# Four-layer graph network on one core: arrays stored by partition, layer 1's weights loaded apart, zero products during the first loads

## Chip, core and metric

The kernel runs on 1 core of one Trainium2 chip, in float32 throughout. The metric is the device time of one execution in microseconds. TensorE is called PE here, VectorE DVE, ScalarE ACT, GpSimd POOL and SyncE SP. SP and ACT start the transfers between HBM and the on-chip memory; these run on the core's 16 DMA engines.

## What is computed

Sixteen graphs (B = 16) of 500 nodes with 128 features each pass four residual blocks, each on relu(layernorm(x)). Block 0 has seven layers; blocks 1 to 3 run once.

```python
# block 0, seven layers; adj gets a diagonal of ones first
q = x @ W_attn[l].T + b_attn[l]
s = (sigmoid(einsum('bid,bjd->bij', q, x)) + 1e-5 * eye) * adj
s = s / sum(s, axis=-1)
x = relu(relu((s @ x) @ W0[l].T + b0[l]) @ W1[l].T + b1[l]) + x0
# after layer 6: x @ Wf.T + bf
# block 1: graph attention (masked softmax over adj, then @ h, @ W)
# block 2: five groups among the first 25 nodes, two normalised graph convolutions each
# block 3: x + relu(adj @ h @ W_rel + b_rel + h @ W_root)
```

## The kernel before

Each graph's 500 nodes are cut into C = 4 chunks of P = 125, one node to a partition. Two graphs run side by side (LANES = 2), in PAIRS = 8 pairs. In a pair the seven layers of both graphs alternate: 14 steps of `half(p, k)`, and step n = 14 p + k is called item n. So items 0, 2, 4, ... of the first pair are layers 0, 1, 2, ... of graph 0, and items 1, 3, 5, ... those of graph 1. The order on each engine is written out by hand, one program per engine, coupled by semaphores; an instruction that waits holds everything behind it on its engine.

One item has on PE: `q_product` (L426, xT with wqT of the layer), `z_product` (L434, eight products with w0T), `logits` (L445, four chunks, each one 125x500 product), `y_sum` (L455, 16 products S x zaug), `y_transpose` (L464) and `second_linear` (L471). In float32 each product shows as two MATMUL instructions. ACT turns the logits into S by a sigmoid (L1141), DVE multiplies S by the transposed adjacency adjT, one `mask` per chunk (L1564), and `y_sum` of item n is issued after `q_product` of item n + 1. The next item's `q_product` needs the `x_add` of its own graph (L1586).

At the start DVE computes the statistics of graph 0's input (`input_stats`, L1445 to L1463), POOL the inverse deviation (`inverse_std`, L988), DVE the normalised rows (`ln_rows`, L1473), PE transposes them (`input_transpose`, L478), ACT writes xT (L1169). Then the same for graph 1; DVE has both ahead of every mask, and PE has `input_transpose(1)` behind the logits of item 0. POOL sets the diagonal of adjT to 1 by four affine_select instructions a graph (`set_diagonal`, L978) and adds bf_rows to X (`add_final_bias`, L999). The masks of an item of layer 0 wait for that diagonal.

On SP the first loads stand in this order: X(0), wqT and w0T of layer 0, adjT(0) (L864), w1T of layer 0 and the biases (L906), adjT(1), then `layer_loads` (L909: layers 1 to 6 of the three weights, wfT, bf_rows, all on one semaphore), then `const_loads` (L911). ACT loads ident, bq and X(1). `q_product` of item 2, the first one of layer 1, waits for all of `layer_loads`. X, adj and adjT lie in HBM as (graph, node, column), so one graph's load has four runs for each partition, of 512 B for X and the output and of 2000 B for the adjacencies. On the chip each partition holds its four chunks one behind the other. The last outputs go out in two full stores (L899) and four half stores of two chunks each (L957, L960, and L1436 on ACT).

Of the kernel before, what the change touches and what calls it, by code (L numbers as in the profile page):

```python
# [16 lines left out]
F32 = mybir.dt.float32  # L17
# [4 lines left out]
B, N, D = 16, 500, 128  # L22
LAYERS = 7
C, P = 4, 125
LANES = 2
# [16 lines left out]
def build(nc, t, out):  # L42

    ctx = ExitStack()
    with ctx:
        def sb(name, shape):
            return ctx.enter_context(nc.sbuf_tensor(name, shape, F32))

        def sem(name):
            return ctx.enter_context(nc.semaphore(name))  # L50
# [3 lines left out]
        wqT = sb("wqT", [D, LAYERS, D])  # L54
        w0T = sb("w0T", [D, LAYERS, D])
        w1T = sb("w1T", [D, LAYERS, D])
# [27 lines left out]
        adjT = [[sb(f"adjT{a}_{i}", [P + 1, C, N]) for i in range(2)] for a in range(LANES)]  # L84
# [15 lines left out]
        LN_IN, LN_ATT, LN_OUT, LN_HID = range(4)  # L100
# [13 lines left out]
        E = [sb(f"E{a}", [P, N]) for a in range(LANES)]  # L114
# [44 lines left out]
        M = ctx.enter_context(nc.psum_tensor("M", [128, 512], F32))  # L159
# [21 lines left out]
        def when_emptied(eng, key):  # L181
            bank, i = fill_of[key]
            eng.wait_ge(emptied[bank], i + 1)
# [4 lines left out]
        def y_out(c):  # L188
# [1 line left out]
            return Y[0:P, c // 2, (c % 2) * (D + 1):(c % 2 + 1) * (D + 1)]  # L190

        start_loaded, first_loaded, layers_loaded, consts_loaded = (
            sem("start_loaded"), sem("first_loaded"), sem("layers_loaded"), sem("consts_loaded"))
        x_loaded = [sem(f"x_loaded{a}") for a in range(LANES)]
        adjT_loaded = [sem(f"adjT_loaded{a}") for a in range(LANES)]
        adjN_loaded = [sem(f"adjN_loaded{a}") for a in range(LANES)]
# [9 lines left out]
        var_ready = [sem(f"var_ready{s}") for s in range(4)]  # L207
# [30 lines left out]
        start_loads = [(ident[:], t["ident"]), (bq[:], t["bq"]), (wqT[:, 0], t["wqT"][:, 0]),  # L238
                       (w0T[:, 0], t["w0T"][:, 0])]
        first_loads = [(w1T[:, 0], t["w1T"][:, 0]), (b0[:], t["b0"]), (b1[:], t["b1"])]  # L240
        layer_loads = [(wqT[:, 1:], t["wqT"][:, 1:]), (w0T[:, 1:], t["w0T"][:, 1:]),
                       (w1T[:, 1:], t["w1T"][:, 1:]),
                       (wfT[:], t["wfT"]), (bf_rows[:], t["bf_rows"])]
        const_loads = [
            (adj25, t["adj25"]), (eye, t["eye"]), (gmask, t["gmask"]),
# [12 lines left out]
        first_value = 16 * len(first_loads)  # L258
        layers_value = 16 * len(layer_loads)
        consts_value = 16 * len(const_loads)  # L260
        x_rows = t["x"].rearrange("b (c p) d -> b p c d", p=P)
        adjT_rows = t["adjT"].rearrange("b (c p) n -> b p c n", p=P)
        adjN_rows = t["adj"].rearrange("b (c p) n -> b p c n", p=P)
        out_rows = out.rearrange("b (c p) d -> b p c d", p=P)

        LAST = PAIRS - 1
        TAIL = PAIRS
# [11 lines left out]
        def chunk(c, width=P):  # L279
            return slice(c * width, (c + 1) * width)  # L280

        def item(m, l):

            return STEPS * (m // LANES) + LANES * l + m % LANES

        def batch_of(n):
            return LANES * (n // STEPS) + n % LANES

        def layer_of(n):
            return n % STEPS // LANES  # L290

        def x_of(n):
            m = batch_of(n)
            return xT[m % LANES][m // LANES % 2]
# [6 lines left out]
        def ln_set(s, m):  # L301

            return m % LANES + (LANES if m // LANES == LAST and ln_sets(s) > LANES else 0)
# [9 lines left out]
        def norm_event(m):  # L313

            return {HEADS: B - 1, B - 1: B}.get(m, m)

        def columns_of(m):
            return slice(rows_of(m)[0], C)
# [72 lines left out]
        with nc.Block() as block:  # L391

            @block.tensor
            def _(pe):
                mm, tp = nc.tensor.matmul, nc.tensor.transpose
# [17 lines left out]
                def fills_bank(ins, key):  # L413
                    ins.then_inc(filled[fill_of[key][0]], 1)

                def q_product(n):
                    l, m = layer_of(n), batch_of(n)
                    if n == LANES:
                        pe.wait_ge(layers_loaded, layers_value)
                    if l == 0:  # L420
                        when_emptied(pe, ("xT", m))
                        if n >= 2:
                            pe.wait_ge(uT_ready, n - 1)
                    else:
                        pe.wait_ge(x_ready, n - 1)
                    mm(M[:, 0:N], wqT[:, l, :], x_of(n)[:], start=True, stop=True)\  # L426
                        .then_inc(q_done, 1)
# [46 lines left out]
                def input_transpose(m, bank):  # L474
                    to = fill(("xT", m), bank)
                    pe.wait_ge(xn_ready[LN_IN], m + 1)
                    for c in range(C):
                        ins = tp(to[:, chunk(c)], xn[LN_IN][:, c, :], ident[0:P, 0:P])  # L478
                    fills_bank(ins, ("xT", m))
# [192 lines left out]
                def half(p, k):  # L672
# [90 lines left out]
                    if p == 0 and k == 12:  # L763
# [4 lines left out]
                                     stop=True)  # L768
                        fills_bank(ins, ("wa",))

                pe.wait_ge(start_loaded, start_value)
                input_transpose(0, "TR")
                for p in range(PAIRS):
# [3 lines left out]
                n, m0, m1 = ITEMS - 1, B - 2, B - 1  # L777
# [74 lines left out]
            def _(sp):  # L852
# [5 lines left out]
                def load_adjT(m):  # L858
                    a, p = m % LANES, m // LANES
                    if p >= 2:  # L860
                        sp.wait_ge(S_ready, C * item(m - 2 * LANES, LAYERS - 1) + C)
                    if p >= 1:
                        sp.wait_ge(adjT_loaded[a], 16 * p)
                    sp.dma_start(adjT[a][p % 2][0:P], adjT_rows[m]).then_inc(adjT_loaded[a], 16)  # L864
# [40 lines left out]
                for to, src in first_loads:  # L905
                    sp.dma_start(to, src).then_inc(first_loaded, 16)  # L906
                load_adjT(1)
                for to, src in layer_loads:
                    sp.dma_start(to, src).then_inc(layers_loaded, 16)  # L909
                for to, src in const_loads:  # L910
# [55 lines left out]
            def _(pool):  # L966
# [5 lines left out]
                def set_diagonal(m):  # L972

                    a, p = m % LANES, m // LANES
                    pool.wait_ge(adjT_loaded[a], 16 * (p + 1))
                    for c in range(C):
                        rows = adjT[a][p % 2][0:P, c, chunk(c)]
                        ins = nc.gpsimd.affine_select(rows, rows, pattern=[[-1, P]],  # L978
                                                      compare_op=ALU.not_equal, fill=1.0, base=0,
                                                      channel_multiplier=1)  # L980
                    ins.then_inc(diag_set, 1)

                def inverse_std(s, m):

                    i, cs = ln_set(s, m), columns_of(m) if s in (LN_OUT, LN_HID) else slice(0, C)
                    e = norm_event(m) if s in (LN_OUT, LN_HID) else m
                    pool.wait_ge(var_ready[s], e + 1)
                    nc.gpsimd.tensor_tensor(rstd[s][i][:, cs], var_eps[s][i][:, cs],  # L988
                                            neg_half[0:P, cs], ALU.pow).then_inc(rstd_ready[s], 1)
                    if s == LN_OUT or s == LN_HID and m < SPLIT or s == LN_ATT and m // LANES == LAST:  # L990
                        pool.wait_ge(rstd_ready[s], e + 1)
                        nc.gpsimd.tensor_tensor(shift[s][i][:, cs], neg_mean[s][i][:, cs],
                                                rstd[s][i][:, cs], ALU.mult)\
                            .then_inc(shift_ready[s], 1)
# [91 lines left out]
                        group_inverse()  # L1086

                inverse_std(LN_IN, 0)
                inverse_std(LN_IN, 1)
                for a in range(LANES):  # L1090
                    set_diagonal(a)
                pool.wait_ge(layers_loaded, layers_value)
                for a in range(LANES):
                    add_final_bias(a)
# [344 lines left out]
            def _(dve):  # L1439
# [26 lines left out]
                def ln_rows(s, m):  # L1466

                    i = m % 2
                    dve.wait_ge(rstd_ready[s], m + 1)
                    if m:  # L1470
                        when_filled(dve, ("xT", m - 1))
                    for c in range(C):
                        ins = ts(xn[s][:, c, :], X[:, m, c, :], mv[s][i][:, c, 0:1],  # L1473
                                 rstd[s][i][:, c:c + 1], ALU.subtract, ALU.mult)
                    ins.then_inc(xn_ready[s], 1)
# [33 lines left out]
                def input_stats(m):  # L1509
                    dve.wait_ge(x_loaded[m % LANES], 16 * (m // LANES + 1))  # L1510
                    ln_stats(LN_IN, m, X[:, m])
# [246 lines left out]
                def fusion_max():  # L1758
                    nc.vector.reduce_max(fsum[:, 0:1], fw[:], AX_X).then_inc(fuse_step, 1)
                    dve.wait_ge(fuse_step, 1)  # L1760
                    ts(fsum[:, 1:2], fsum[:, 0:1], -1.0, None, ALU.mult).then_inc(fmax_ready, 1)
# [12 lines left out]
                def half(p, k):  # L1774
# [107 lines left out]
                    if p == 0 and k == 12:  # L1882
                        attention_weights()
                        fusion_max()

                for m in range(LANES):
                    input_stats(m)
                    ln_rows(LN_IN, m)
# [4 lines left out]
                n, m0, m1 = ITEMS - 1, B - 2, B - 1  # L1893
# [136 lines left out]
```

## Time and profile before

| | us |
|---|---|
| median of 3 runs | 1409.7 |
| lowest and highest | 1409.45, 1410.0 |
| the profiled execution, its own time | 1409.81 |
| its span in the trace | 1408.0 |
| PE busy | 1377.2 (98%) |
| DVE, ACT, POOL busy | 936.3, 845.4, 171.1 |
| moved by DMA | 61.83 MB, 44 GB/s on average |

Times in the trace count from the start of the span. The busy time of PE is the union of its matmuls, which overlap slightly in the record. A wait is put down to the event that released it last.
### The profile page before, as it was taken

To read this page: it belongs to the slowest core of one execution; us is meant where nothing else is said; L and a number is where in the kernel's file an instruction comes from. 1 tells how busy PE (TensorE), PEld (TensorE's weight loads), DVE (VectorE), ACT (ScalarE), POOL (GpSimd) and SP (SyncE) were. 2 spreads that over 40 slices of the span, in tenths; PEclk is the share of its full clock that TensorE was granted. 3 is DMA by queue.
4 is the path that set the end of the run, shared out by engine and by line. 5 is a ranking of instruction groups with operands and counts; after the bars stand their busy time and mean duration, and the time that the engine had idled before them with its cause. 6 is when DMAs were issued, how large, how long until landed. Compare 5 with 4: busy or idle time off the path is not lost.

```text
span 1408.0 us, 22992 instructions
## 1 busy us (share of the span) xinstructions
PE 1377.2 (98%) x8508; PEld 1032.7 (73%) x8508; DVE 936.3 (67%) x2762; ACT 845.4 (60%) x1562; POOL 171.1 (12%) x212
## 2 busy tenths in 40 slices
PE   6999999999999999999999999999999999999998
PEld 4667767777777767777777777777777777776797
DVE  3666776667665876567766677665766567665774
ACT  3444457654676458764576646765467645677673
POOL 2011000010001110111112111111011110111122
PEclk9999999999999999999999999999999999999999
DMA  5300100020001210022000220002100111001031
GB/s 175 120 20 1 64 10 1 9 91 31 2 1 65 82 41 1 0 76 91 9 31 2 85 80 13 24 21 86 61 9 30 40 61 52 9 29 49 33 106 46
DMA packets 45128, 61.83 MB, mean 44 GB/s; under 512 B 2289, under 2 KB 44378, under 8 KB 45018
## 3 DMA queue, kind: packets, MB, share of 16 engines
q1 hardware_dynamic: 43970, 59.91, 12.3%
q8 instruction: 69, 1.13, 0.3%
q10 hardware_dynamic: 1048, 0.45, 0.1%
q14 instruction: 41, 0.34, 0.1%
HBM read 56.06 MB, written 4.10 MB: 43 GB/s over the span
## 4 chain that ended last, share of the span: by engine, by line
PE 92%; DVE 3%; ACT 1%; SPq 1%; DMA 1%; issue 1%
PE Y L455 28%; PE L L445 24%; PE M L426 7%; PE Z L434 7%; PE M L471 7%; PE L L512 4%; PE Y L464 3%; PE L L632 3%; PE L L504 2%; PE L L520 1%; DMA bf_rows<-in_bf_rows 1%; PE L L486 1%; PE L L628 1%; PE L L600 1%; SPq L909 1%
## 5 line engine op out<-in xcount | busy, mean ns | idle before, releaser
L445 PE MATMUL L<-qT,xT 128*125 128x500 f32 x896 | 431.2, 583 | 0.0
L455 PEld LDWEIGHTS Y<-zaug,S 125*125 125x125 f32 x3584 | 409.9, 187 | 11.1 <-issue 11.0
L455 PE MATMUL Y<-zaug,S 125*125 125x129 f32 x3584 | 417.8, 274 | 0.0
L1564 DVE TENSOR_TENSOR S<-S,adjT 125x500 f32<-125x500 f32 x448 | 301.9, 693 | 111.9 <-ACT S L1141 100.0
L1141 ACT ACTIVATE S<-L 125x500 f32<-125x500 f32 x448 | 253.8, 587 | 45.7 <-PE L L445 45.5
L1571 DVE SCALAR_TENSOR_TENSOR ysum<-zaug,Y 125x258 f32<-125x258 f32 x224 | 94.9, 424 | 204.4 <-PE Y L455 203.9
L445 PEld LDWEIGHTS L<-qT,xT 128*125 128x125 f32 x896 | 150.0, 188 | 102.8 <-issue 85.5
L1137 ACT ACTIVATE zaug<-Z 125x512 f32<-125x512 f32 x112 | 66.9, 597 | 153.0 <-PE Z L434 152.6
L988 POOL TENSOR_TENSOR rstd<-var_eps,neg_half 125x4 f32<-125x4 f32 (+1 forms) x66 | 72.3, 1095 | 663.5 <-DVE var_eps L1463 574.0
L434 PEld LDWEIGHTS Z<-w0T,xT 128*125 128x125 f32 x896 | 113.7, 189 | 36.0 <-issue 36.0
L426 PE MATMUL M<-xT,wqT 128*128 128x500 f32 x224 | 116.9, 603 | 5.5 <-DVE xT L1586 2.6
L471 PE MATMUL M<-tT,w1T 128*128 128x500 f32 x224 | 116.1, 600 | 2.6 <-ACT tT L1156 2.4
L434 PE MATMUL Z<-w0T,xT 128*125 128x128 f32 x896 | 117.2, 274 | 0.0
L1131 ACT ACTIVATE qT<-M,bq 128x500 f32<-128x500 f32 x112 | 75.7, 676 | 66.0 <-PE M L426 65.7
L1580 DVE TENSOR_SCALAR yn<-ysum,yrec 125x128 f32<-125x128 f32 x448 | 108.3, 284 | 7.9
L464 PEld LDWEIGHTS Y<-ident,yn 125*128 125x128 f32 x448 | 56.7, 141 | 65.1 <-issue 40.1
L1164 ACT ACTIVATE uT<-M,b 128x500 f32<-128x500 f32 x112 | 75.8, 677 | 47.4 <-PE M L471 47.4
L1586 DVE TENSOR_TENSOR xT<-xT,uT 128x500 f32<-128x500 f32 x112 | 75.9, 678 | 25.4 <-ACT uT L1164 20.0
L1154 ACT ACTIVATE tT<-Y,b 128x250 f32<-128x250 f32 x84 | 39.3, 467 | 84.9 <-PE Y L464 84.9
L464 PE MATMUL Y<-ident,yn 125*128 125x125 f32 x448 | 79.5, 271 | 2.6 <-DVE yn L1580 2.6
L512 PEld LDWEIGHTS L<-PT,H 125*128 125x128 f32 x448 | 58.9, 192 | 25.9 <-issue 25.9
L471 PEld LDWEIGHTS M<-tT,w1T 128*128 128x128 f32 x224 | 34.0, 189 | 45.8 <-ACT tT L1156 45.0
(252 smaller groups left out, 1452.4 us busy)
## 6 DMA issues: line engine op xcount, KB each, us to landing
adjT<-in_adjT SPq DMA_DIRECT2D x18, 976.6 KB
adjN<-in_adj SPq DMA_DIRECT2D x16, 976.6 KB
adj<-in_adjT SPq DMA_DIRECT2D x14, 976.6 KB
X<-in_x SPq DMA_DIRECT2D x15, 250.0 KB
out_x<-X SPq DMA_DIRECT2D x14, 250.0 KB
w1g<-in_w1g SPq DMA_DIRECT2D x1, 640.0 KB
w2g<-in_w2g SPq DMA_DIRECT2D x1, 640.0 KB
wqT<-in_wqT SPq DMA_DIRECT2D x1, 384.0 KB
```

The lines of the kernel that those rows point to most:

```text
L426: mm(M[:, 0:N], wqT[:, l, :], x_of(n)[:], start=True, stop=True)\
L434: ins = mm(Z[0:P, c, :], x_of(n)[:, chunk(c)], w0T[:, l, :], start=True, stop=True)
L445: mm(LOGIT[c], x_of(n)[:, chunk(c)], qT[:], start=True, stop=True)\
L455: ins = mm(y_out(ic), S[:, jc, chunk(ic)], zaug[a][:, jc, :], start=(jc == 0), stop=(jc == C - 1))
L464: ins = tp(Y[:, h, chunk(c % 2)], yn[:, c, :], ident[0:P, 0:P])
L471: mm(M[:, 0:N], w1T[:, layer_of(n), :], tT[:], start=True, stop=True)\
L512: ins = mm(to[:, 0:P], H[m % LANES][:, jc, :], probs_tile(m, c)[:, chunk(jc)], start=(jc == 0), stop=(jc == C - 1))
L1141: fn(S[:, c, :], LOGIT[c], ACT.Sigmoid).then_inc(sig_ready, 1)
L1564: tt(S[:, c, :], S[:, c, :], adjT[m % LANES][m // LANES % 2][0:P, c, :], ALU.mult).then_inc(S_ready, 1)
L1571: stt(ysum[:, 2 * h:2 * h + 2, :], zaug[a][:, 2 * h:2 * h + 2, :], EPS_EYE, Y[0:P, h, 0:2 * w].rearrange("p (c w) -> p c w", w=w), ALU.mul ...
L1580: ins = ts(yn[:, c, :], ysum[:, c, 0:D], yrec[:, c:c + 1], None, ALU.mult)
L1586: tt(x_of(n)[:], x_of(n)[:], uT[:], ALU.add).then_inc(x_ready, 1)
```

## The change

It has four parts. First, x, adj, adjT and the output are laid out in HBM as (graph, partition, chunk, column) by the host, so a partition's part of a load or store is one run, four times as long: 2048 B for X, 8000 B for the adjacencies; the half stores have runs of 1024 B in place of 512 B. Second, the weights of layer 1 are loaded by three transfers of their own (`next_loads`) behind adjT(1), with a semaphore of their own; item 2 waits for that one, and item 4 for the remaining layers. Third, DVE first writes zeros to E[0] (125x500), and PE multiplies them into bank M, three times once the zeros are there and twice more once graph 0's variance is ready, ahead of the first real transpose. Fourth, on POOL `set_diagonal(0)` moves ahead of `inverse_std(LN_IN, 1)`.

```diff
@@ SP's lists
-        layer_loads = [(wqT[:, 1:], t["wqT"][:, 1:]), (w0T[:, 1:], t["w0T"][:, 1:]),
-                       (w1T[:, 1:], t["w1T"][:, 1:]),
+        next_loads = [(wqT[:, 1], t["wqT"][:, 1]), (w0T[:, 1], t["w0T"][:, 1]),
+                      (w1T[:, 1], t["w1T"][:, 1])]
+        next_value = 16 * len(next_loads)
+        layer_loads = [(wqT[:, 2:], t["wqT"][:, 2:]), (w0T[:, 2:], t["w0T"][:, 2:]),
+                       (w1T[:, 2:], t["w1T"][:, 2:]),
                        (wfT[:], t["wfT"]), (bf_rows[:], t["bf_rows"])]
...
-        x_rows = t["x"].rearrange("b (c p) d -> b p c d", p=P)
-        adjT_rows = t["adjT"].rearrange("b (c p) n -> b p c n", p=P)
-        adjN_rows = t["adj"].rearrange("b (c p) n -> b p c n", p=P)
-        out_rows = out.rearrange("b (c p) d -> b p c d", p=P)
+        x_rows, adjT_rows, adjN_rows, out_rows = t["x"], t["adjT"], t["adj"], out
@@ PE
                     if n == LANES:
+                        pe.wait_ge(next_loaded, next_value)
+                    if n == 2 * LANES:
                         pe.wait_ge(layers_loaded, layers_value)
...
+                def warm_up(count):
+
+                    for i in range(count):
+                        mm(M[0:P, 0:N], E[0][:, 0:P], E[0][:], start=True, stop=True)
+
+                pe.wait_ge(warm_ready, 1)
+                warm_up(3)
+                pe.wait_ge(var_ready[LN_IN], 1)
+                warm_up(2)
                 pe.wait_ge(start_loaded, start_value)
                 input_transpose(0, "TR")
@@ SP
                 load_adjT(1)
+                for to, src in next_loads:
+                    sp.dma_start(to, src).then_inc(next_loaded, 16)
                 for to, src in layer_loads:
                     sp.dma_start(to, src).then_inc(layers_loaded, 16)
@@ POOL
                 inverse_std(LN_IN, 0)
+                set_diagonal(0)
                 inverse_std(LN_IN, 1)
-                for a in range(LANES):
-                    set_diagonal(a)
+                set_diagonal(1)
@@ DVE
+                nc.vector.memset(E[0][:], 0.0).then_inc(warm_ready, 1)
                 for m in range(LANES):
                     input_stats(m)
@@ host
+    def by_partition(v):
+        return v.reshape(B, C, P, v.shape[-1]).transpose(0, 2, 1, 3)
...
-    out = nc.dram_tensor("out_x", (B, N, D), F32, kind="ExternalOutput").ap()
+    out = nc.dram_tensor("out_x", (B, P, C, D), F32, kind="ExternalOutput").ap()
```

## Rows read from the trace of the kernel before

**Rows 1.** The page: busy time, and the 40 slices of PE.

```profile
PE 1377.2 (98%) x8508; PEld 1032.7 (73%) x8508; DVE 936.3 (67%) x2762; ACT 845.4 (60%) x1562; POOL 171.1 (12%) x212
...
PE   6999999999999999999999999999999999999998
```

**Rows 2.** Waits, 0 to 32 us: us in total, times, longest.

```profile
POOL adjT L978 <- DMA adjT<-in_adjT: 11.8, 2, 9.9
...
PE M L426 <- DMA bf_rows<-in_bf_rows: 1.5, 1, 1.5
```

**Rows 3.** Timeline, 0 to 36 us: start, us, engine, line.

```profile
2.73 4.99 SPq L906 DMA_DIRECT2D w1T<-in_w1T  x1
...
5.69 0.87 DVE L1445 BATCH_NORM_STATS2 stats<-X 125x6 f32<-125x128 f32 x4 [5.69 <-DMA X<-in_x]
...
9.63 1.07 PE L478 MATMUL L<-ident,xn 125*128 125x125 f32 x4 [9.63 <-DVE xn L1473]
9.78 6.61 SPq L909 DMA_DIRECT2D wqT<-in_wqT  x1
...
11.38 2.04 PE L426 MATMUL M<-xT,wqT 128*128 128x500 f32 x2 [0.68 <-ACT xT L1169]
...
13.74 1.01 POOL L988 TENSOR_TENSOR rstd<-var_eps,neg_half 125x4 f32<-125x4 f32 x1 [5.41 <-DVE var_eps L1463]
...
14.79 1.12 DVE L1473 TENSOR_SCALAR xn<-X,mv,rstd 125x128 f32<-125x128 f32 x4 [1.12 <-POOL rstd L988]
...
16.68 1.03 POOL L978 TENSOR_SCALAR_AFFINE_SELECT adjT<-adjT 125x125 f32<-125x125 f32 x4 [1.92 <-DMA adjT<-in_adjT]
...
17.73 2.45 DVE L1564 TENSOR_TENSOR S<-S,adjT 125x500 f32<-125x500 f32 x4 [1.83 <-POOL adjT L978]
...
20.42 3.71 PE L455 MATMUL Y<-zaug,S 125*125 125x129 f32 x32
...
27.61 1.03 POOL L978 TENSOR_SCALAR_AFFINE_SELECT adjT<-adjT 125x125 f32<-125x125 f32 x4 [9.91 <-DMA adjT<-in_adjT]
...
31.36 1.10 PE L426 MATMUL M<-xT,wqT 128*128 128x500 f32 x2 [1.48 <-DMA bf_rows<-in_bf_rows]
...
32.30 3.71 PE L455 MATMUL Y<-zaug,S 125*125 125x129 f32 x32
```

**Rows 4.** The chain that ended last, from 28 us: start, us, what.

```profile
32.47 3.54 PE Y L455 x32
...
42.56 3.62 PE Y L455 x32
```

**Rows 5.** The end: timeline, then two windows (last two columns DMA share, GB/s).

```profile
1403.22 0.26 SPq L960 DMA_DIRECT2D out_x<-X  x1
...
1400.00:1402.00 2.00, 2.00 (x20) 2.00 (x20) 0.00 (x0) 0.00 (x0) 0.00 (x0) 1.00 0.36 109
...
1407.00:1408.00 1.00, 0.00 (x0) 0.00 (x0) 0.00 (x0) 0.00 (x0) 0.00 (x0) 0.56 0.02 5
```

**Rows 6.** DMA queues, 12.5 to 16 us: packets, MB, share of 16 engines.

```profile
q1 hardware_dynamic: 223, 0.43, 32.5%
```

**Rows 7.** DMA queues, 1403 to 1406 us.

```profile
DMA packets 647, 0.32 MB, mean 108 GB/s; under 512 B 14, under 2 KB 647, under 8 KB 647
...
q1 hardware_dynamic: 393, 0.20, 21.7%
q10 hardware_dynamic: 254, 0.13, 14.1%
```

**Rows 8.** DMA queue, 17 to 22 us.

```profile
q1 hardware_dynamic: 495, 1.21, 101.7%
```

**Rows 9.** PE around 1291 us: timeline, then a window (0.50 is the granted clock).

```profile
1289.64 1.11 PE L426 MATMUL M<-xT,wqT 128*128 128x500 f32 x2 [2.13 <-DVE xT L1586]
...
1291.83 5.00 PE L455 MATMUL Y<-zaug,S 125*125 125x129 f32 x32
...
1291.06:1294.47 3.41, 3.41 (x19) 3.41 (x18) 0.46 (x3) 2.78 (x7) 0.00 (x0) 0.50 0.32 126
```

More of the change, by code:

```diff
@@ L190, in y_out @@
             return Y[0:P, c // 2, (c % 2) * (D + 1):(c % 2 + 1) * (D + 1)]
-        start_loaded, first_loaded, layers_loaded, consts_loaded = (
-            sem("start_loaded"), sem("first_loaded"), sem("layers_loaded"), sem("consts_loaded"))
+        start_loaded, first_loaded, next_loaded, layers_loaded, consts_loaded = (
+            sem("start_loaded"), sem("first_loaded"), sem("next_loaded"), sem("layers_loaded"),
+            sem("consts_loaded"))
+        warm_ready = sem("warm_ready")
         x_loaded = [sem(f"x_loaded{a}") for a in range(LANES)]
@@ L1986 @@
     layout = {
-        "x": a["x"],
-        "adj": a["adj"],
-        "adjT": a["adj"].transpose(0, 2, 1),
+        "x": by_partition(a["x"]),
+        "adj": by_partition(a["adj"]),
+        "adjT": by_partition(a["adj"].transpose(0, 2, 1)),
         "ident": np.eye(128, dtype=np.float32),
@@ L2025 @@
                                  kind="ExternalInput").ap()
-    out = nc.dram_tensor("out_x", (B, N, D), F32, kind="ExternalOutput").ap()
+    out = nc.dram_tensor("out_x", (B, P, C, D), F32, kind="ExternalOutput").ap()
     build(nc, t, out)
     r = run_bass_kernel_spmd(nc, [arrays], core_ids=[0])
-    return r.results[0]["out_x"]
+    return r.results[0]["out_x"].transpose(0, 2, 1, 3).reshape(B, N, D)
```

## Prediction

> **What bounds the kernel now.** I read the page first: TensorE (PE) is busy 98% of a span of 1408.0 us, and only the first of its 40 slices is low [rows 1]. A change that takes no matmul out can therefore gain only at the two ends. The waits of the first 32 us say where PE or what feeds it stands still for a transfer: DVE for X, GpSimd for adjT (11.8 us in two waits), PE for the layer weights (1.5 us, put down to bf_rows, the last of its five loads) [rows 2]. No other wait for a load by PE, DVE, ACT or GpSimd appears in the whole execution, so the later loads of adjT, adjN, adj3 and X, which also become runs of 8000 B and 2048 B, are worth nothing: PE hides them. The timeline of the start gives the landmarks [rows 3]: batch 0's X lands at 5.69, adjT(0) at 16.68, adjT(1) at 27.61, the layer weights at 31.36. From the second y_sum on the chain is PE alone, at 10.1 us a step (32.47 to 42.56, and the same further on) [rows 4]. So the start is measured by one number, the beginning of y_sum(1), 32.30 now in the timeline; whatever moves it moves everything behind it. At the other end PE and DVE are done at 1403.2, and the last 4.8 us are output stores [rows 5].
>
> **What a packet costs.** Loads whose destination has 125 partitions keep about a third of the 16 DMA engines busy: 32.5% with adjT alone, 35.8% with stores (21.7 + 14.1), that is five engines [rows 6, 7]. A 2000 B packet took 0.325 x 16 x 3.5 us / 223 = 82 ns, a 512 B one 0.358 x 16 x 3 us / 647 = 27 ns. By packets per time the pace of an engine is 78.5 ns and 23.2 ns (they overlap a little). A straight line through both gives 80 ns for 2048 B, 42 ns for 1024 B and 302 ns for 8000 B (estimates). So an X load or a full store goes from 100 x 23.2 = 2.3 us to 25 x 80 = 2.0 us, a half store from 1.16 to 1.06, a whole adjacency from 7.85 to 7.55. The runs are four times as long, the time is 4 to 13% less, and the transfer stays on five engines, since the partition count is what it was. Beside this row stands the Trainium skill, "DMA: Bandwidth & Descriptors", section on why a DMA increments its semaphore by 16: the number of engines is the largest divisor, up to 16, of the slowest dimension; for 125 that is five, so by the page as by the row the new layout spreads nothing wider. Had it used all 16, adjT would land some 5 us earlier.
>
> **When adjT(0) lands (call it A).** Now 16.68. Two X loads save 0.6 and adjT(0) 0.3: 15.75. Below that: X(0)'s first packets are slow (landing at 5.69 though 2.3 us of packets start at about 1.6), and a quarter of the descriptors may take away up to 1.2: 14.6. Above: fewer descriptors also unblock the queue. SP stood 4.99 us at w1T and 6.61 us at the first layer load [rows 3], because the adjacency ahead had not been taken in. Without that, layer 1's weights and most of the layer loads (0.84 MB) are issued while adjT(0) is in flight. The trace shows what this does: from 17 to 22, with the 1.2 MB of layer weights beside adjT(1), all 16 engines are busy yet a packet takes 1.017 x 16 x 5 / 495 = 164 ns [rows 8], and adjT(1) needs 10.9 us (16.68 to 27.61) instead of 7.85. So 3.1 us are lost for 1.2 MB, 2.2 us for 0.84 MB. A lies between 14.6 and 18.0. I take half the relief and half the contention and round down: A = 16.0.
>
> **GpSimd's new order.** set_diagonal(0) moves ahead of inverse_std(1), so GpSimd stands at adjT(0) with batch 1's inverse deviation behind it; behind that stand DVE's ln_rows(1) and, in DVE's order, all masks of item 0, and PE's input_transpose(1). Now inverse_std(1) is done at 14.75, long before A, and the masks start 1.05 after A. After: diagonal 1.03, rstd 1.01, xn 1.12, with 0.15 of gaps: masks start at A + 3.3. PE then needs the transposes (half of the 1.07 that they took at the slow pace), xT 0.7 (10.70 to 11.38) and q_product(1) 0.94 (31.36 to 32.30), 2.4 with gaps: y_sum(0) at A + 5.7 = 21.7, against 20.42 [rows 3]. The masks (2.45) end at A + 5.75, in time for its fourth product. The old order would have given about A + 3.5. This move costs what the loads save; it would be free only if adjT(0) landed before batch 1's variance, and X(1) cannot be late enough for that. For batch 1 the new order is neutral.
>
> **Layer 1's weights by themselves.** y_sum(1) follows y_sum(0) by 11.9 us now (20.42 to 32.30), and by 10.1 when nothing is awaited. The missing 1.8 is adjT(1), whose diagonal ends at 28.6, and the five layer loads. After, adjT(1) lands at A + 8 to 11, at the latest 27.0; item 1 needs its diagonal at y_sum(0) + 7.1 = 28.8, and item 2 needs layer 1's weights at y_sum(0) + 9.1 = 30.8. The three loads of 64 KB are directly behind adjT(1): 24 packets an engine x 23 ns = 0.6 us. Both arrive in time and the 1.8 us are gone. The rest of the layers is needed by item 4, 20 us later. add_final_bias still waits for it, but its output is first used by the next pair, at some 140 us. Sum: y_sum(1) at 21.7 + 10.1 = 31.8, 0.5 earlier.
>
> **Zero products.** TensorE's first products run at half pace: the first q_product 2.04, a later one 1.10 [rows 3]. A zero product has its shape. Three of them from about 1.4 last to 7.5 at the most, the two behind them to 9.7 or 11.6, depending on the clock; X(0) gives its xn at 8.4 to 9.5. So the warmed chain (transposes 0.5, q_product 0.9, z_product some 0.4 shorter, X up to 1.2 earlier) brings item 0's logits to an end near 15.5 instead of near 18. That is worth nothing, since PE then waits for A + 3.4 = 19.4; it costs nothing either, even if the products end at 11.6. But it opens a hole of nearly 4 us in PE. The trace has one case of this: after 2.13 us without a matmul (to 1289.64) the granted clock fell to 0.50, the 1.2 GHz level, for 3.41 us, and y_sum took 5.00 instead of 3.71 [rows 9]; half of 3.41 us of work is 1.7 us. The hole of 1.5 us before 31.36 had no such effect [rows 3]. I count 1.2 us for the new hole: the stretch of 3.41 us would begin inside it, so that about 1 us of it falls on idle time, and the rest runs at half. The Trainium skill, "TensorE: Matmul & The Clock Gate", section on what is actually happening, says the same: the throttled state is the default, and activity releases it. By that rule the zero products of this change sit at the wrong place, ahead of a wait instead of in it; the row carries the price. With it y_sum(1) stands at 33.0, 0.7 later than now.
>
> **The end.** Two full and four half stores keep five engines busy from 1397.3 to 1407.2, at 0.36 share and 109 GB/s [rows 5]. They hold 2 x 2.32 + 4 x 1.16 = 9.3 us of packets, after the change 2 x 2.0 + 4 x 1.06 = 8.3. The last stores are issued at 1402.79 and 1403.22, still 1 us before they could start, so 1.0 us comes off the end; bounds 0.5 and 1.5.
>
> **Sum.** +0.7 at the start, -1.0 at the end: -0.3 against the profiled execution's 1409.81, whose span is 1408.0. That execution is 0.1 above the median of the three runs, 1409.7; so I forecast 1409.4.
>
> **Rivals.** (1) *No cost of the clock and an early landing.* A = 15.0 and a hole that falls so that the clock stays: y_sum(1) at 30.8, -1.5; end -1.0: 1407.2. If in addition the half-clock stretch at 1291 isn't hit in the shifted schedule, another -1.7: 1405.5. For it: the gap there is short, and one of 1.4 us passed without. Against: a 4 us hole is twice the one that lowered the clock. Chance 0.25, of which 0.13 lies below 1406.9. (2) *GpSimd's order with contention, on the slow side.* A = 18.0, y_sum(0) at 23.7, and two half-clock stretches (2.4): y_sum(1) at 36.2, +3.9; end -1.0: 1412.6. It decides the sign from A = 16.3 on: there the start's loss equals the end's gain. For it: the slowed packets of [rows 8]; against: contiguous 8000 B runs may suffer less. Chance 0.15, of which 0.08 is above 1412.5. (3) *The change doesn't do what it says*: packets stay 2000 B. Then A = 16.68 or later, y_sum(1) at 32.5 and 1.2 on it, the end unchanged: 1411.1. Against: loads contiguous on both sides should be cut by whole rows. Chance 0.05. The forecast has 0.55.
>
> **The range.** 1406.5 to 1411.6 leaves out about 0.1 on each side. A difference of 0.2% (2.8 us) is about what a measurement of this kernel tells from none. Faster by more: 0.15; within: 0.77; slower: 0.08.
>
> **What the profile will show.** Right: packets of adjT at a quarter of the count; affine_select right behind the landing, rstd of batch 1 after it, masks 3.3 after A; a granted clock of 0.50 just before or in y_sum(0); q_product(2) waiting for no load; stores over 1 us earlier after the last matmul. Wrong: A before 14.5, masks started 1 us after A, no idle time ahead of input_transpose(1), or another half-clock stretch in the middle.

## The result, and the profile after

| | before | after |
|---|---|---|
| median of 12 runs, us | 1409.99 | 1413.04 |
| lowest and highest | 1409.45, 1411.76 | 1412.02, 1414.34 |
| the profiled execution, its own time | 1409.81 | 1413.66 |
| its span | 1408.0 | 1411.9 |

The ratio after to before is 1.0018, with a 95% interval of 1.001 to 1.0026. The forecast was 1409.4 with a range of 1406.5 to 1411.6: the time lies 1.4 us above the range. Before has two groups of times, eight executions from 1409.45 to 1410.12 and four from 1411.61 to 1411.76; all twelve of after lie above both. The mean granted clock of the twelve lies between 0.995 and 0.999, and the lowest is that of the profiled execution. So the others were at half clock for less long. The profiled one, 0.6 us above their median, is the one taken apart below. In the page of after, PE is busy 8.6 us longer than in [rows 1], and 6.9 us of that are the five zero products (x10 instructions).

```profile
PE 1385.8 (98%) x8518; PEld 1035.8 (73%) x8518; DVE 937.2 (66%) x2763; ACT 846.0 (60%) x1562; POOL 171.0 (12%) x212
...
PE   8999999999999999999999999999999999998998
...
DMA packets 15810, 61.83 MB, mean 44 GB/s; under 512 B 2337, under 2 KB 5310, under 8 KB 15700
```

The packets fell from 45128 to 15810, so the layout does what it says. The start answers to [rows 3]. Timeline of after, columns as there:

```profile
1.43 5.00 PE L778 MATMUL M<-E 125*125 125x500 f32 x6 [1.43 <-DVE E L1901]
...
5.28 0.87 DVE L1460 BATCH_NORM_STATS2 stats<-X 125x6 f32<-125x128 f32 x4 [3.90 <-DMA X<-in_x]
...
6.82 1.94 PE L778 MATMUL M<-E 125*125 125x500 f32 x4 [0.39 <-DVE var_eps L1478]
...
10.52 1.10 PE L430 MATMUL M<-xT,wqT 128*128 128x500 f32 x2 [0.68 <-ACT xT L1184]
...
13.65 4.12 SPq L924 DMA_DIRECT2D wfT<-in_wfT  x1
...
15.85 1.03 POOL L993 TENSOR_SCALAR_AFFINE_SELECT adjT<-adjT 125x125 f32<-125x125 f32 x4 [7.93 <-DMA adjT<-in_adjT]
...
16.85 1.01 POOL L1003 TENSOR_TENSOR rstd<-var_eps,neg_half 125x4 f32<-125x4 f32 x1
17.81 3.25 SPq L924 DMA_DIRECT2D bf_rows<-in_bf_rows  x1
17.90 1.11 DVE L1488 TENSOR_SCALAR xn<-X,mv,rstd 125x128 f32<-125x128 f32 x4 [5.53 <-POOL rstd L1003]
18.93 2.44 DVE L1579 TENSOR_TENSOR S<-S,adjT 125x500 f32<-125x500 f32 x4
...
19.16 0.68 PE L482 MATMUL L<-ident,xn 125*128 125x125 f32 x4 [3.05 <-DVE xn L1488]
...
20.51 2.04 PE L430 MATMUL M<-xT,wqT 128*128 128x500 f32 x2 [0.68 <-ACT xT L1184]
...
22.34 5.69 PE L459 MATMUL Y<-zaug,S 125*125 125x129 f32 x32
...
25.76 1.03 POOL L993 TENSOR_SCALAR_AFFINE_SELECT adjT<-adjT 125x125 f32<-125x125 f32 x4 [7.90 <-DMA adjT<-in_adjT]
...
31.47 1.87 DVE L1579 TENSOR_TENSOR S<-S,adjT 125x500 f32<-125x500 f32 x2 [2.26 <-ACT S L1156]
...
34.99 1.27 PE L459 MATMUL Y<-zaug,S 125*125 125x129 f32 x10
```

Read it from the landing of adjT(0) at 15.85: diagonal, rstd, xn, one behind the other on two engines, with the masks behind xn at 18.93 and PE standing 3.05 us before input_transpose(1). Then q_product(1) takes 2.04 instead of 1.10 and y_sum(0) 5.69 instead of 3.71. The windows (us, PE busy and count, granted clock, DMA share, GB/s) show why:

```profile
16.00:19.50 3.50, 0.45 (x4) 1.00 0.91 196
19.60:26.40 6.80, 6.12 (x23) 0.50 0.45 157
26.50:30.00 3.50, 3.50 (x28) 1.00 0.97 298
```

For 6.8 us, against 3.41 in [rows 9], the granted clock is 0.50. y_sum(1) starts at 34.99, 2.69 later than in [rows 3]. That difference then stays within 0.1 us for 106 items. It grows once more, to 3.73, where the stretch at half clock near 1291 lay before. Timeline of after there:

```profile
1292.37 1.68 PE L430 MATMUL M<-xT,wqT 128*128 128x500 f32 x2 [2.14 <-DVE xT L1601]
1293.85 1.91 PE L438 MATMUL Z<-w0T,xT 128*125 128x128 f32 x8
1295.56 4.01 PE L459 MATMUL Y<-zaug,S 125*125 125x129 f32 x32
...
1300.19 1.37 PE L508 MATMUL L<-ident,E 125*125 125x125 f32 x8 [0.62 <-ACT E L1206]
```

Before, the stretch began with z_product and covered y_sum [rows 9]. It began 1.42 us after the start of q_product; now it begins 0.39 us after it (at 1292.76), covers q_product and z_product, and y_sum starts 1.04 us later than the rest of the shift. What y_sum itself loses at half clock costs little: behind it PE waits for ACT's exponentials (L508), 0.62 us here and 0.88 us in e10, where the clock stays. ACT's work for them starts with the output of z_product, and z_product is what comes later now. The last part is the end. From the last matmul to the end of the span it was 5.28 us and is 5.40, so the difference of the spans is 2.69 + 1.04 + 0.12 = 3.85. The end in windows of after (all engines, then clock, share, GB/s):

```profile
1408.00:1409.00 1.00, 0.00 (x0) 0.00 (x0) 0.00 (x0) 0.00 (x0) 0.00 (x0) 0.91 0.33 110
1409.00:1410.00 1.00, 0.00 (x0) 0.00 (x0) 0.00 (x0) 0.00 (x0) 0.00 (x0) 0.50 0.29 102
1410.00:1411.00 1.00, 0.00 (x0) 0.00 (x0) 0.00 (x0) 0.00 (x0) 0.00 (x0) 0.50 0.10 36
```

The stores still run on five engines at the 109 GB/s of [rows 5], and in the last microsecond some of the five are done before the others.

### The profile page after: what moved, and what is told of

The parts are those of the page before. It is cut to its first block, busy times and chain, and to the rows that moved or that the text cites. A ratio compares the mean times of both kernels' runs of the same rounds, so it can differ in the third digit from the quotient of the medians.

```text
span 1411.9 us, 23017 instructions
## 1 busy us (share of the span) xinstructions
PE 1385.8 (98%) x8518; PEld 1035.8 (73%) x8518; DVE 937.2 (66%) x2763; ACT 846.0 (60%) x1562; POOL 171.0 (12%) x212
## 2 busy tenths in 40 slices
DMA packets 15810, 61.83 MB, mean 44 GB/s; under 512 B 2337, under 2 KB 5310, under 8 KB 15700
## 4 chain that ended last, share of the span: by engine, by line
PE 93%; DVE 3%; ACT 2%; DMA 1%; issue 1%; POOL 0%; SPq 0%; POOLq 0%; DVEq 0%; ACTq 0%
PE Y L459 28%; PE L L449 24%; PE M L430 7%; PE Z L438 7%; PE M L475 7%; PE L L516 4%; PE Y L468 3%; PE L L636 3%; PE L L508 2%; PE L L524 1%; DMA adjT<-in_adjT 1%; PE L L490 1%; PE L L632 1%; PE L L604 1%; DVE S L1579 1%
```

## Experiments

Each kernel is after with the edit shown, unless it says before. Times are medians, with the ratio to before and its interval. The runs of before in the same series had medians of 1409.89 (e1 to e4), 1410.13 (e5, e7, e8, e9) and 1409.74 (e6, e10, e11, e12). The last two columns are the starts of y_sum in the profiled executions; before they were 20.42 and 32.30 [rows 3].

| kernel | us | ratio, interval | y_sum(0) | y_sum(1) |
|---|---|---|---|---|
| after | 1413.04 | 1.0018, 1.001 to 1.0026 | 22.34 | 34.99 |
| e1_old_order | 1407.23 | 0.998, 0.9971 to 0.9989 | 18.53 | 30.04 |
| e2_no_zeros | 1410.84 | 1.0006, 0.9997 to 1.0015 | 23.05 | 34.99 |
| e3_layout_only | 1410.58 | 1.0003, 0.9994 to 1.0011 | 21.49 | 32.63 |
| e4_fill_hole | 1411.28 | 1.0008, 0.9999 to 1.0017 | 21.77 | 32.91 |
| e5_old_output | 1407.31 | 0.9979, 0.997 to 0.9988 | 18.40 | 29.89 |
| e6_next_only | 1409.96 | 0.9996, 0.9987 to 1.0005 | 21.43 | 31.70 |
| e7_order_only | 1410.58 | 1.0011, 1.0001 to 1.002 | 22.34 | 32.62 |
| e8_split_loads | 1405.79 | 0.9964, 0.9951 to 0.9977 | 17.04 | 27.79 |
| e9_split_all | 1404.36 | 0.9955, 0.9942 to 0.9968 | 17.30 | 28.12 |
| e10_late_fill | 1402.99 | 0.9948, 0.9936 to 0.9961 | 17.27 | 28.66 |
| e11_split_no_zeros | 1404.42 | 0.9961, 0.9947 to 0.9974 | 19.85 | 30.13 |
| e12_bias_later | 1410.11 | 0.9999, 0.999 to 1.0008 | 22.41 | 32.68 |

**e1: GpSimd's old order.**

```diff
                 inverse_std(LN_IN, 0)
-                set_diagonal(0)
                 inverse_std(LN_IN, 1)
-                set_diagonal(1)
+                for a in range(LANES):
+                    set_diagonal(a)
```

> The changed kernel with POOL's old order: inverse_std(1) ahead of both diagonals. Theory 1 (POOL's new order holds batch 1 behind adjT(0), opens a hole in PE of some 3 us, and in it the clock falls for 6.8 us): adjT(0) still lands near 15.9, the masks start 1.1 later at 17.0 instead of 18.9, no granted clock of 0.50 before 1290, y_sum(0) at 18.4 instead of 22.3, y_sum(1) at about 30 (then adjT(1), at 25.8, limits), so 5 us less than the changed kernel: about 1408, 2 us faster than before. Theory 2 (the packets of 8000 B and the earlier issue of the weights slow the start): y_sum(1) stays near 35, the time near 1413. Theory 3 (the zero products leave the clock in a worse state whatever follows): a stretch of 0.50 stays between 15 and 30, y_sum(1) at 33 or later, 1411.

5.8 us faster than after, and 2.7 faster than before. The other three parts together are a gain, and the order more than takes it away. Timeline of e1:

```profile
16.27 0.59 PE L482 MATMUL L<-ident,xn 125*128 125x125 f32 x4
16.60 1.03 POOL L993 TENSOR_SCALAR_AFFINE_SELECT adjT<-adjT 125x125 f32<-125x125 f32 x4 [1.80 <-DMA adjT<-in_adjT]
17.59 1.10 PE L430 MATMUL M<-xT,wqT 128*128 128x500 f32 x2 [0.73 <-ACT xT L1184]
17.66 2.45 DVE L1579 TENSOR_TENSOR S<-S,adjT 125x500 f32<-125x500 f32 x4 [1.71 <-POOL adjT L993]
18.53 4.78 PE L459 MATMUL Y<-zaug,S 125*125 125x129 f32 x32
```

The transposes of graph 1 follow the logits without a hole, although adjT(0) is not there yet. y_sum(0) takes 4.78 because it starts before its last masks, but it ends at 23.31, against 28.03 in after. Its granted clock is 1.00 until the last matmul. It has no stretch at half clock near 1291 either, though the hole there is the same (2.14 us). That differs from execution to execution: six of the eleven took 1407.05 to 1407.23 us with a mean granted clock of 0.999 or 1.000, the other five 1407.46 to 1408.26 with 0.998. Before, whose profiled execution has the stretch, has ten of 75 with 1.000 (1409.31 to 1409.75).

**e2: without the zero products.**

```diff
-                pe.wait_ge(warm_ready, 1)
-                warm_up(3)
-                pe.wait_ge(var_ready[LN_IN], 1)
-                warm_up(2)
...
-                nc.vector.memset(E[0][:], 0.0).then_inc(warm_ready, 1)
```

> The changed kernel without the zero products and the memset, POOL's new order kept. Theory 1: the first products are slow again, item 0's logits end near 17.5 instead of 16, so the hole before input_transpose(1) shrinks from 3.05 us to about 1.5, the clock doesn't fall, y_sum(0) starts near 21.7 (19.1 + 2.4) and runs 3.7 instead of 5.7 us, y_sum(1) at about 31.8 instead of 35.0: 1410, 3 us less than the changed kernel. Theory 2: the zero products don't matter, y_sum(1) stays at 35, 1413. Theory 3: as theory 1.

2.2 us faster than after by the medians: with the new order, the zero products cost time. In the two profiled executions y_sum(1) starts at 34.99 in both, and the 1.4 us between them arise near 1291; the gain at the start is that of the executions without the fall. I had expected no fall of the clock in the shorter hole. Timeline, then a window of e2:

```profile
19.92 0.62 PE L482 MATMUL L<-ident,xn 125*128 125x125 f32 x4 [1.85 <-DVE xn L1484]
21.22 2.04 PE L430 MATMUL M<-xT,wqT 128*128 128x500 f32 x2 [0.68 <-ACT xT L1180]
23.05 4.33 PE L459 MATMUL Y<-zaug,S 125*125 125x129 f32 x32
```

```profile
20.90:24.30 3.40, 3.08 (x8) 0.50 0.42 151
```

A hole of 1.85 us was followed by 3.41 us at half clock, one of 3.05 by 6.83. The eleven times lie from 1410.7 to 1411.5 (eight) and near 1412.2 (three), and the profiled one, with the fall, is among the upper three. Two of the lower ones, 1410.72 and 1410.84, have a mean granted clock of 1.000, where 3.41 us at half clock would leave 0.9988, so they are without it. For the other six this is argued, not shown. The cold chain (q_product(0) 2.04) costs nothing, since it ends ahead of the wait.

**e4: three more zero products in the hole.** Their result in M is overwritten.

```diff
                     if n == 0:
+                        warm_up(3)
                         input_transpose(1, "TR")
```

> The changed kernel with three more zero products on PE just ahead of input_transpose(1), 2.5 us of work in the hole of 3.05 us; everything else as in the changed kernel. Theory 1: the clock stays at 1.00 (no 0.50 before 1290), y_sum(0) at 21.5 and 3.7 us long, y_sum(1) at 31.7: 3.3 us less than the changed kernel, about 1409.8, level with before. Theory 2: no change, 1413. Theory 3 (zero products harm): more of them make it worse or leave it, 1413 or more.

Timeline, then a window of e4:

```profile
16.01 2.68 PE L779 MATMUL M<-E 125*125 125x500 f32 x6
...
19.53 0.62 PE L482 MATMUL L<-ident,xn 125*128 125x125 f32 x4 [0.84 <-DVE xn L1489]
20.83 1.10 PE L430 MATMUL M<-xT,wqT 128*128 128x500 f32 x2 [0.68 <-ACT xT L1185]
21.77 3.71 PE L459 MATMUL Y<-zaug,S 125*125 125x129 f32 x32
...
30.30 1.55 DVE L1602 TENSOR_TENSOR xT<-xT,uT 128x500 f32<-128x500 f32 x1
...
31.77 2.33 DVE L1580 TENSOR_TENSOR S<-S,adjT 125x500 f32<-125x500 f32 x2
```

```profile
16.00:26.00 10.00, 8.48 (x52) 1.00 0.58 165
```

No fall, q_product and y_sum(0) at full pace, 1.8 us faster than after. With adjT(0)'s landing at 16.22, y_sum(0) ends at landing + 9.26; in after it ends at landing + 12.18. The clock cost 2.9 us there. Near 1291 e4 has the stretch at half clock again, and y_sum there is 1.24 us later than the shift before it. Expected was 1409.8, and 1.5 of it failed to come. At the start, y_sum(1) is at 32.91 instead of 31.7: 0.4 is the later landing, and the rest the x_add of graph 0, 1.55 us instead of 0.68, for which q_product(2) waits 0.77. Then the masks of item 1 take 2.33 for two instead of 1.27, and y_sum(1) 4.39 instead of 3.71. e12 takes up that point.

**e7 and e6: one part alone, from before.** e7 has only GpSimd's new order, e6 only the three loads of layer 1 with their semaphore.

```diff
+                set_diagonal(0)
                 inverse_std(LN_IN, 1)
-                for a in range(LANES):
-                    set_diagonal(a)
+                set_diagonal(1)
@@ e6 instead
+                        pe.wait_ge(next_loaded, next_value)
+                    if n == 2 * LANES:
                         pe.wait_ge(layers_loaded, layers_value)
```

> The kernel before with POOL's new order alone (set_diagonal(0) ahead of inverse_std(1)). Theory 1: masks start 3.1 after adjT(0), which lands near 16.7, so at 19.8 instead of 17.7, and PE stands idle for about 2 us ahead of input_transpose(1); the slow first products leave the hole short, so the clock falls in some executions and not in others. y_sum(0) at 22.4, y_sum(1) near 32.8 without a fall and near 34.5 with one: 1410.5 to 1412.5. A rival, that the order costs only together with the layout or the zero products, expects 1409.9.

> The kernel before with layer 1's weights loaded by themselves and nothing else. adjT(1) still lands near 27.6, masks of item 1 from 28.7; item 2's q_product no longer waits for the last of five loads (31.36) but for three of 64 KB behind adjT(1), and follows its x_add at 30.5: y_sum(1) at 31.5 instead of 32.3, 0.8 us faster, 1409.1. A rival: the add_final_bias that still waits for the layers then meets item 1's masks and gives it back: 1409.9.

The order alone moves y_sum(0) by 1.92 us, to landing + 5.54. But y_sum(1) moves by 0.31 only, because before waits for adjT(1) and bf_rows at that place anyway; y_sum(2) is 1.16 later than before, since one of item 1's masks takes 1.52 us instead of 0.68. The median rises by 0.45. Its times lie in two groups, 1410.4 to 1410.6 and 1412.8 to 1413.8; the profiled one, 1410.55, has no fall at the start; the granted clocks of the upper ones are 0.997 to 0.999. The next loads alone bring y_sum(1) forward by 0.60, although y_sum(0) came 1.0 us later (21.43): without zero products the slow first products last longer in some executions, and item 0's logits took 4.40 us here against 3.62 before, 4.77 in e3 and 3.72 in the kernels with zero products (after, e1). The median difference of +0.2 is inside its interval, and the gain is partly lost near 1291, where y_sum stands 0.7 us later than the shift before it. So neither part alone decides much: the order hurts once the later waits that hid it are gone. The zero products alone, from before, were not run.

**e3: the layout alone, and e5: e1 with the old layout of the output.**

```diff
@@ e3, from before
...
+        x_rows, adjT_rows, adjN_rows, out_rows = t["x"], t["adjT"], t["adj"], out
@@ e5, from e1
-        x_rows, adjT_rows, adjN_rows, out_rows = t["x"], t["adjT"], t["adj"], out
+        x_rows, adjT_rows, adjN_rows = t["x"], t["adjT"], t["adj"]
+        out_rows = out.rearrange("b (c p) d -> b p c d", p=P)
...
```

> The kernel before with the layout by partition alone. Theory 1: adjT(0) lands at 15.9 instead of 16.7, adjT(1) near 26, masks 1.05 after, y_sum(0) at 19.7 to 20.4 (the slow first products now limit), the layer weights still hold item 2, to about 30.5: y_sum(1) at 31.5 instead of 32.3, so 0.8 less at the start, nothing at the end: 1409.2, within 0.1% of before. Theory 2: slower than before by 1 us or more, y_sum(1) at 33 or later.

> The changed kernel with POOL's old order, and with the output laid out as before (stores of 512 B runs); against the same with the new output layout (1407.2). My forecast's term for the end says that the longer runs save 1.0 us, so this should give 1408.2, with 6.3 us from the last matmul to the end of the span. The rival, from the traces so far (5.28 us from the last matmul to the end before, 5.36 to 5.41 in all kernels with the new layout): stores of 2048 B and 1024 B gain nothing, 1407.2 and 5.3 us.

Longer runs alone give no gain (1410.58 against 1409.89, interval on both sides of 1). adjT(0) landed at 17.49, later than the 16.68 of [rows 3], beside the layer loads that were issued earlier; y_sum(0) is 1.07 us later, also because of the slow logits. At the end e5 needs 5.27 us from the last matmul to the end of its span and e1 5.36: the stores of 512 B are as fast as those of 2048 B.

**e8 and e9: the same transfers on more engines.** Each load of X and adjT (e8), and each store too (e9), is cut into one of 112 and one of 13 partitions; the order is that of e1, and waits count 32 where they counted 16.

```diff
+        PARTS = (slice(0, 112), slice(112, P))
...
-                    sp.dma_start(adjT[a][p % 2][0:P], adjT_rows[m]).then_inc(adjT_loaded[a], 16)
+                    for r in PARTS:
+                        sp.dma_start(adjT[a][p % 2][r], adjT_rows[m][r]).then_inc(adjT_loaded[a], 16)
@@ e9 too
+                    for r in PARTS:
+                        sp.dma_start(out_rows[m][r], X[r, m]).then_inc(out_stored[m % 2], 16)
```

> The changed kernel with POOL's old order and each load of X and adjT cut in two by partitions, 112 and 13, so that it can run on 16 and 13 DMA engines instead of five. If the five engines bound the landing of adjT (the rows of before show 0.33 of 16 engines busy), 1.5 MB at some 24 GB/s an engine take 4 us: adjT(0) lands near 7.5 instead of 15.9, adjT(1) near 11, item 0's masks follow its sigmoids, y_sum(0) at about 17.5 and y_sum(1) at 27.7 instead of 30.0: 1405. The rival, that the HBM side or the descriptors limit and not the number of engines, expects no change: 1407.2.

> As the kernel with the loads split, and the stores cut in 112 and 13 partitions too. If five engines bound the end, the last stores take some 2.8 us after the last matmul instead of 5.3: 2.5 us less than with the loads alone, about 1402.5. The rival expects the end unchanged, 1405.

e8 is 1.4 us faster than e1 and e9 2.9 faster. In e8 the diagonal of adjT(0) starts at 10.45, ahead of the logits it is needed for; from 3 to 13 us the share is 1.00 and more, with 232 to 267 GB/s. It has the stretch at half clock near 1286 and e1 has not, which takes away 0.8 of the 2.2 us by which its y_sum(1) is ahead of e1's. In e9 the time from the last matmul to the end fell from 5.36 to 3.13 us; y_sum(1) starts 0.3 us later than in e8, so the profiled executions differ by 1.8 us, and the medians by 1.4 where 2.5 was expected. A window at 1286 and one at the end of e9:

```profile
1286.40:1289.80 3.40, 3.40 (x17) 3.35 (x16) 0.98 (x4) 2.10 (x5) 0.00 (x0) 0.51 0.32 132
1400.00:1401.00 1.00, 0.00 (x0) 0.00 (x0) 0.00 (x0) 0.00 (x0) 0.00 (x0) 1.00 0.85 241
```

The stores run at 241 GB/s on 0.85 of the engines instead of 109 on 0.32. This was the term that the change aimed at with longer runs. The Trainium skill, "DMA: Bandwidth & Descriptors", section on why a DMA increments its semaphore by 16, says that a transfer uses as many engines as the largest divisor, up to 16, of its slowest dimension: that is five for 125 and sixteen for 112. By that rule the trace agrees: shares of about a third uncut, 0.85 to 1.0 cut.

**e10: two products in the late hole of e9,** whose result in M is overwritten.

```diff
+                    if n == 109:
+                        pe.wait_ge(uT_ready, n - 1)
+                        for i in range(2):
+                            mm(M[:, 0:4 * P], ident[:], w1g[:].rearrange("p g h -> p (g h)")[:, 0:N], start=True, stop=True)
                     q_product(n)
```

> The kernel with loads and stores split, with two added products (w1g by ident into bank M, their result is overwritten) on PE ahead of q_product of item 109, in the hole of 2.1 us in which the clock was seen to fall at 1286 to 1291 in four of the traces. If the fall there is what costs the executions that have it 1.7 to 2.7 us: no 0.50 between 1280 and 1300, and the time 1.5 us below that of the split kernel (1404.4), 1402.9. If the fall there is harmless, because DVE or ACT limits that stage: 1404.4, or 0.2 above it for the added products.

Timeline of e10:

```profile
1283.74 1.84 PE L685 MATMUL M<-w1g,ident 128*128 128x500 f32 x4
1286.04 1.10 PE L431 MATMUL M<-xT,wqT 128*128 128x500 f32 x2 [0.46 <-DVE xT L1613]
1286.98 1.04 PE L439 MATMUL Z<-w0T,xT 128*125 128x128 f32 x8
1287.86 3.71 PE L460 MATMUL Y<-zaug,S 125*125 125x129 f32 x32
```

The idle time is 0.46 us instead of 2.14, the clock stays at 1.00, and the median falls by 1.4 us, to 1402.99. All five executions have a mean granted clock of 1.000, those of e9 0.999. In the profiled executions 0.9 us can be seen there: near 1291 e9 falls back 0.47 us against before and e10 gains 0.42. This is the fastest version, 0.52% below before.

**e11: e9 without zero products** (the edit of e2 on e9).

> The kernel with loads and stores split, without the zero products and their memset. With adjT(0) landed early PE has no hole before input_transpose(1), so here the zero products can pay: without them the first transposes and q_product run at half pace, 0.5 + 0.9 + 0.4 us later, and the first logits too: y_sum(1) near 29.5 instead of 27.8 to 28.1, about 1405.9 against 1404.4. If they pay nothing even here: 1404.4.

The medians differ by 0.06 us, but they don't compare like with like. In the profiled executions y_sum(1) is 2.0 us later without zero products (30.13, 28.12). That execution took 1406.18, in the upper one of two groups: two at 1405.9 and 1406.2 with a mean granted clock of 0.999, as in all five of e9, and three at 1404.3 to 1404.4 with 1.000, which leaves no room for the late stretch at half clock. The upper two are 1.7 us above e9's median, and the lower three 1.4 above e10's, whose clock is also 1.000. So in a chain that does wait for PE I put the zero products at some 1.5 us, an estimate from these few executions; the expected 1405.9 holds at e9's clock only.

**e12: e4 with add_final_bias moved to GpSimd's items 3 and 4.**

```diff
+                    if p == 0 and k in (3, 4):
+                        pool.wait_ge(layers_loaded, layers_value)
+                        add_final_bias(k - 3)
...
-                pool.wait_ge(layers_loaded, layers_value)
-                for a in range(LANES):
-                    add_final_bias(a)
```

> The changed kernel with the hole filled by three zero products (1411.3), and POOL's two add_final_bias moved from ahead of item 0 into items 3 and 4. In the filled kernel they ran at 29.8 beside item 1's last masks: two masks took 2.33 us instead of 1.27, y_sum(1) 4.39 instead of 3.71, and y_sum(2) came 0.67 later than y_sum(1) would have it. If POOL's adds are the cause: two masks at 1.27, y_sum(1) 3.7 long, 0.7 us less, 1410.6. If the masks were slowed by the transfers of that time instead: no change, 1411.3.

Timeline of e12:

```profile
29.55 1.27 DVE L1580 TENSOR_TENSOR S<-S,adjT 125x500 f32<-125x500 f32 x2 [2.22 <-ACT S L1157]
30.94 0.68 DVE L1602 TENSOR_TENSOR xT<-xT,uT 128x500 f32<-128x500 f32 x1
31.69 0.68 DVE L1580 TENSOR_TENSOR S<-S,adjT 125x500 f32<-125x500 f32 x1
...
32.68 3.50 PE L459 MATMUL Y<-zaug,S 125*125 125x129 f32 x30
```

The masks and the x_add are back at 0.68 each, and the median is 1.2 us below e4. In e3, e4 and e7 y_sum(2) lies 0.7 to 0.9 us further behind that of before than y_sum(1) does; in e12 the distance stays. DVE's masks run slower while GpSimd adds bf_rows to X. The Trainium skill, "GPSIMD Engine Reference", section 1, Specifications, says that GpSimd and DVE share their interfaces to the on-chip memory and contend when the DVE instruction has two inputs there, as a mask has; by that rule the runs agree, at 2.33 us for two masks instead of 1.27. In e8 to e10 the adds met item 0's yn, where two took 1.72 to 2.36 us instead of 0.48, and PE waited 0.46 to 1.10 us for them. The move of e12 was not tried on those, the fastest kernels.

## Why the prediction was wrong

**Packets and five engines: right.** Whole rows went out as packets of 8000 B at 302 ns (forecast 302) and of 2048 B at 84 ns (80); these are medians.

**A: right.** Forecast 16.0, measured 15.85 (16.2 to 16.9 in e1, e2, e4, e5 and e12, which have the same loads), with contention as forecast: SP was unblocked earlier (stalls of 3.72, 2.36, 1.77, 4.12 in place of 4.99 and 6.61), and the 8000 B packets took some 550 ns beside the layer weights.

**GpSimd's new order: right in its parts.** Masks at A + 3.1 (forecast 3.3), y_sum(0) at A + 5.54 in e7 and A + 5.55 in e4 (forecast 5.7). Measured to the end of y_sum(0), it costs 2.5 us against the old order (A + 9.25 in e7, A + 6.71 in e1). What was wrong is the sentence that it only costs what the loads save: the gain of the other three parts doesn't need it, and y_sum(1) of e1 starts 2.3 us before that of before.

**Layer 1's weights: right.** q_product(2) waits for no load, and adjT(1) landed at 25.76, before it was needed.

**Zero products: the term that failed.** The prediction placed the fall of the clock in the right hole, but counted one stretch of 3.41 us, partly on idle time, at 1.2 us. In the profiled execution it was 6.83 us and cost 2.9 (end of y_sum(0) at landing + 12.18, against + 9.26 in e4). [rows 9] was taken as the size of every fall, while it only shows what one hole of 2.13 us did. The steps from forecast to measurement at y_sum(1): 33.0, less 0.3 for A and the parts above, plus 1.7 for the clock, plus 0.6 for slowed masks, gives 35.0. The masks' 0.6 is a term that the prediction did not have: it looked at who waits for add_final_bias, and not at who works beside it.

**The stretch at 1291: named only as a gain.** The prediction counted -1.7 for its absence. It did not count that it may fall on other work: q_product and z_product in place of part of y_sum, +1.04. Against the shift ahead of it, the y_sum there starts 0.4 us earlier in the kernels without a fall (e1, e2, e3, e5, e7, e10) and 0.4 to 1.2 later in those with one (after, e4, e6, e8, e9, e11, e12). These are the profiled executions; which of them has the fall is not settled by the kernel, as e1 shows. So before's stretch cost 0.4 us and not 1.7, and the others 0.8 to 1.6.

**The end: wrong.** -1.0 forecast, +0.12 measured. The step that failed is the price of a store's packet, put on a straight line through the paces of 512 B and 2000 B. Packets of 1024 B took 46 ns (forecast 42), which makes a half store 1.15 us, as before (1.16). Packets of 2048 B took 84 ns in the median but 105 in the mean (forecast 80). The 512 B packets overlap (27 ns each at a pace of 23.2), those of 1024 B hardly, at shares of 0.36 and 0.32, and so five engines moved 109 GB/s with either size of run. In the last microsecond they also finish unevenly, at 0.10 share. e5 shows the gain is nil, e9 that the count of engines is what matters (-2.2).

**Sum.** Forecast at the span: 0.7 - 1.0 = -0.3. Measured: 2.69 + 1.04 + 0.12 = 3.85. The likeliest case had the right mechanism; the time was that of the second rival, by its clock, at half for twice as long, and not by its landing of 18.0. With the fall at 2.9 instead of 1.2 the forecast would have been 1411.1, and with no gain at the end 1412.1, within 1 us of the median.

What stays open: why adjT(0) lands between 10.4 and 12.5 in e8 to e11, although all 16 engines are busy from 3 us on; why the same late hole of 2.1 us lowers the clock in some executions and not in others; why before has two groups of times, 2 us apart; and the value of the zero products beyond the estimate at e11.

## What to carry to other kernels

Before a step is moved ahead of a wait, list everything behind it on its engine and ask what the next engine does in the meantime: a hole in PE costs itself and then the half clock behind it, and products meant to keep the clock up belong into the hole. Ahead of it they cost 2.2 us here, and paid only where what follows waits for PE itself (e11). Since the fall comes in some executions only, compare the granted clock of every execution, and not the medians alone. Look at the share of busy DMA engines before making runs longer: a third busy with 125 partitions was cured by cutting each transfer into 112 and 13, and not by longer runs. Beside each thing that gets earlier, look at what it will now run beside.

## What the runs showed of the hardware

- The granted clock fell to 0.50 after idle times of 1.85 us (e2) and 2.13 to 2.14 us (before, after and others) of PE, not in each execution, and stayed there 3.41 or 6.83 us; a hole of 3.05 us gave the longer one. Where products filled the hole to 0.84 (e4), 1.20 (e12) or 0.46 us (e10) it stayed at 1.00 there.
- Loads of X and adjT cut for 16 engines kept all of them busy and moved 232 to 267 GB/s together with the weights (e8); five engines moved 109 GB/s with packets of 512 B or 1024 B (the ends of before and after) and 123 with 2000 B (before, 12.5 to 16 us).
- Two masks took 2.33 us instead of 1.27 on DVE while GpSimd added bf_rows to X beside them (e4), and the two adds took 3.14 us. In after they overlapped with the masks for 0.7 us only: the adds took 2.50, the masks 1.87. Two yn took 2.36 instead of 0.48 beside the adds of e8.
